# Four norm and mixing stages folded into the product keys' programs, and step sizes computed later

**Profile.** One profiled execution on the slowest core, in us unless ns is written; L12 is line 12 of the kernel. 1 busy time (PEld: TensorE's weight loads), 2 busy tenths in 40 slices (PEclk: granted clock), 3 DMA queues, 4 the chain that ended last, 5 costly groups with the idle time before them and its releaser, 6 DMA issues. The chain is left out here.

```text
span 1664.8 us, 30502 instructions
## 1 busy us (share of the span) xinstructions
PE 1179.6 (71%) x6877; PEld 713.0 (43%) x6882; DVE 1336.2 (80%) x6994; ACT 681.9 (41%) x1778; POOL 883.2 (53%) x1521
## 2 busy tenths in 40 slices
PE   4679985687777877868777777777777765633442
PEld 2134431232332323325667767776666652212221
DVE  4644555798998989946788888888888876799996
ACT  3521286647446465414333333333333332133331
POOL 1000010798998989943356655665665560144444
PEclk9879997789799898989555555555555557756665
DMA  3012130000000000035100000000000000000000
GB/s 92 7 35 66 43 89 9 2 1 0 1 0 1 0 1 0 1 84 91 11 0 6 6 0 6 0 6 6 0 6 0 6 1 7 1 4 6 7 6 7
DMA packets 75382, 25.59 MB, mean 15 GB/s; under 512 B 56916, under 2 KB 72774, under 8 KB 75110
## 3 DMA queue, kind: packets, MB, share of 16 engines
q1 hardware_dynamic: 75318, 24.93, 6.7%
HBM read 20.47 MB, written 4.19 MB: 15 GB/s over the span
## 5 line engine op out<-in xcount | busy, mean ns | idle before, releaser
L2506 DVE TENSOR_TENSOR_SCAN ls_st<-ls_a,ls_carry,ls_b_ps 128x512 f32<-128x512 f32 x192 | 234.4, 1262 | 27.8 <-ACT ls_a L2419 27.8
L2319 POOL TENSOR_TENSOR ls_qs<-ls_st,ls_qq 128x1024 f32<-128x1024 f32 x96 | 225.2, 2354 | 34.5 <-DVE ls_st L2506 20.2
L2358 PE MATMUL ls_y_ps<-ls_qs,top_ident 128*128 128x512 f32 x384 | 185.2, 629 | 6.8 <-POOL ls_qs L2319 6.8
L1790 ACT ACTIVATE tc_wb<-tc_state_ps 128x34 f32<-128x34 f32 x257 | 51.2, 199 | 324.2 <-PE tc_state_ps L1778 323.6
L2306 POOL TENSOR_TENSOR ls_a<-ls_sig,ls_nk 128x1024 f32<-128x1024 f32 x72 | 169.0, 2348 | 9.6 <-ACT ls_nk L2404 9.6
L2419 ACT ACTIVATE ls_a<-ls_a 128x1024 f32<-128x1024 f32 x96 | 100.9, 1055 | 160.2 <-POOL ls_a L2306 124.2
L1778 PE MATMUL tc_state_ps<-l1t_grad,l1t_up 128*64 128x17 f32 x1024 | 164.1, 268 | 0.0
L1778 PEld LDWEIGHTS tc_state_ps<-l1t_grad,l1t_up 128*64 128x64 f32 x1024 | 153.7, 227 | 0.0
L1766 PE MATMUL tc_p_ps<-tc_wb,l1t_ab 128*64 128x17 f32 x512 | 93.4, 263 | 75.5 <-DVE tc_wb L1866 72.3
L1632 POOL COPY l1t_raw<-l1t_kT 128x32 f32 (+1 forms) x66 | 13.8, 209 | 230.6 <-PE tc_state_ps L1778 230.6
L1759 PE MATMUL tc_p_ps<-tc_wb,l1t_kq 128*64 128x17 f32 x1024 | 108.1, 277 | 30.4 <-ACT tc_wb L1790 30.4
(11 more groups left out here) (448 smaller groups left out, 3589.8 us busy)
## 6 DMA issues: line engine op xcount, KB each, us to landing
l_moe_w<-in_moe_w SPq DMA_DIRECT2D x34, 192.0 KB, 2.4
turned_scratch<-tp_token SPq DMA_DIRECT2D x8, 256.0 KB, 3.2
l1t_rows<-turned_scratch SPq DMA_DIRECT2D x8, 256.0 KB, 5.3
emb_ids_i<-in_ids SPq DMA_DIRECT2D x1, 1024.0 KB, 4.9
l1t_raw<-in_cos SPq DMA_DIRECT2D x4, 256.0 KB, 3.5
l1t_tokens<-in_sin SPq DMA_DIRECT2D x4, 256.0 KB, 4.6
hidden_scratch<-l1t_zbar SPq DMA_DIRECT2D x8, 128.0 KB, 3.2
l1t_tokens<-hidden_scratch SPq DMA_DIRECT2D x8, 128.0 KB, 2.1
```

The lines of the kernel that those rows point to most:

```text
L2319: nc.gpsimd.tensor_tensor(qs[n % QS][:], st[n % ST][:], qq[:, 2 * p:2 * p + 2, :], ALU.mult).then_inc(S["qs_ready"], 1)
L2358: mm = nc.tensor.matmul(y_ps[:], ident[:], qs[n % QS][:, j, :], start=False, stop=(p == PAIRS_N - 1 and j == 1))
L2506: V.tensor_tensor_scan(st[n % ST][:, j, :], a_[p][:, j, :], b_ps[:, j, :], carry[:, k % NT, 2 * p + j:2 * p + j + 1], ALU.mult, ALU.add).t ...
```

**Timings so far.**

| What | Value |
|---|---|
| Median of three runs | 1666.93 us |
| Profiled execution: its own time / span | 1666.58 us / 1664.8 us |
| VectorE busy | 1336.2 us (80%) |
| TensorE busy | 1179.6 us (71%) |
| GpSimd busy | 883.2 us (53%) |
| ScalarE busy | 681.9 us (41%) |
| VectorE, sum over 128 x 512 in the finishing norm | 0.68 us |
| VectorE, product of 128 x 512 in the finishing norm | 0.69 us |
| VectorE, weighting a 50 x 128 tile in the product keys | 0.28 us |
| ScalarE, load of a function table | 1.28 us |

**Computes.**

```python
def layer_norm(x, w, b, eps=1e-06):
    mu = x.mean(-1, keepdims=True)
    var = jnp.mean((x - mu) ** 2, -1, keepdims=True)
    return (x - mu) * jax.lax.rsqrt(var + eps) * w + b
# ttt_linear, after 256 sequential steps over 8 tokens each
lr = jax.nn.sigmoid(einsum('bnkc,hdc->bhnkd', Xc, lr_w) + lr_b)     # step sizes
    out = xq + layer_norm(Z1_bar, gamma, beta)                      # finishing norm, per head
y = outs.transpose(1, 2, 0, 3, 4)...reshape(Bb, Ll, C)
c_hidden = layer_norm(y, pn_w, pn_b)                                # feature norm
# the mixer's end
z_long = h_red @ qnet_w.T
z_ttt = c_hidden @ qnet_w.T
gain = jax.nn.sigmoid(attn.max(-1) * 4.0 - 2.0)[..., None]          # one per token
out = z_long + gain * (z_ttt - z_long)
h = h + out
# product keys, on _layernorm(h)                                    # last norm
q = (x @ W_q).reshape(b, n, 2, HEADS, DIM_KEY)
sim = jnp.einsum('pbnhd,hkpd->pbnhk', q, keys)
sx, ix = jax.lax.top_k(sim[0], 16); sy, iy = jax.lax.top_k(sim[1], 16)
scores, pk_idx = jax.lax.top_k(all pairwise sums, 16)
h_ = gelu(einsum('bnd,bnhkd->bnhk', x, down_embed[pk_idx]))
h = h + jnp.einsum('bnhk,bnhkd->bnd', softmax(scores) * h_, up_embed[pk_idx])
```

**Modification.** The four stages between the recurrence and the product keys are no longer blocks of their own. The finishing norm is done chunk by chunk in the product keys' programs, and the feature norm, the mixing and the last norm are done with tokens on partitions, in units of 2, 2, 4, 4 and 4 token tiles: TensorE multiplies each tile by a matrix that holds both the mixing weights (gamma and centring folded in) and the centring alone, ScalarE squares and sums along the free dimension, and VectorE scales by one number per token. The first chunk is done before the first ranking, the second around the first two, and the third and fourth between the tiles 1 to 4 and 5 to 8. The similarities have one PSUM buffer (two banks) where they had two. The gain is kept as one number per token, and its broadcast over channels at the end of preparation is gone. In preparation the step sizes are computed after the second chunk's projection and turns, and the rows of the last chunk are loaded and scaled inside the recurrence. The recurrence prepares one group of four steps less. The diff, cut to its core:

```diff
-def product_keys(nc, weights, ident, xn, h, out):
-
+def product_keys(nc, weights, ident, ones_over_d, ttt, h, h_red, gcol, norm, qnet, qnet_loaded, nred, xn, hn, spare, out):
+
+    UNITS = ((0, 2), (2, 4), (4, 8), (8, 12), (12, 16))
+    CHUNK = (0, 0, 1, 2, 3)
...
-            buf[b]["sim"] = s.ps(f"sim{b}", [D, GROUPS, N_KEYS])
-        xd_ps, wt_ps = s.ps("xd", [CAND, CH]), s.ps("wt", [CAND, CH])
+        sim_ps = s.ps("sim", [D, GROUPS, N_KEYS])
+        xd_ps, wide_ps = s.ps("xd", [CAND, CH]), s.ps("wt", [D, CH])
+        wt_ps = wide_ps[0:CAND, :]
         out_ps = s.ps("out", [D, CH])
+        ev_ps, p_ps = s.ps("ev", [D, CH]), [s.ps(f"p{x}", [D, CH]) for x in range(2)]
...
+                turn_piece(sp, scratch, zbar, hidden, tokens_written, tokens_read, PIECES - 1)
...
+                def add_base(c):
+                    x = base[:, 4 * c:4 * c + 4, :]
+                    pool.wait_ge(S["xu_stored"], c + 1)
+                    P.tensor_tensor(x, x, gu[:], ALU.add).then_inc(S["base_added"], 1)
...
+                def banks_free(c):
+                    if c == 1:
+                        pe.wait_ge(S["xu_stored"], 1)
+                    elif c:
+                        pe.wait_ge(S["hn_ready"], UNITS[c][1])
+
+                def residual(c, bank):
+                    banks_free(c)
+                    for t in range(4):
+                        nc.tensor.matmul(bank[:, t * D:(t + 1) * D], h[:, tile(4 * c + t)], ident[:], start=(t == 0), stop=False,
+                                         skip_group_check=True)
+                        mm = nc.tensor.matmul(bank[:, t * D:(t + 1) * D], h_red[:, tile(4 * c + t)], qnet[:], start=False,
+                                              stop=(t == 3), skip_group_check=True)
+                    mm.then_inc(S["x_ready"], 1)
+
+                def difference(c, bank):
+                    banks_free(c)
+                    pe.wait_ge(S["nred_ready"], c + 1)
+                    for t in range(4):
+                        mm = nc.tensor.matmul(bank[:, t * D:(t + 1) * D], nred[:, tile(4 * c + t)], qnet[:], start=(t == 0),
+                                              stop=(t == 3), skip_group_check=True)
+                    mm.then_inc(S["u_ready"], 1)
...
+                def turn(c):
+                    pe.wait_ge(S["y_done"], c + 1)
+                    pe.wait_ge(S["ev_stored"], EV["turn", c])
+                    for q in range(4):
+                        mm = nc.tensor.transpose(ev_ps[:, q * D:(q + 1) * D], y[:, q * D:(q + 1) * D], ident[:])
+                    mm.then_inc(S["turned"], 1)
+
+                def project(u):
+                    pe.wait_ge(S["raw_ready"], CHUNK[u] + 1)
+                    if u == 0:
+                        pe.wait_ge(S["mixer_stored"], 1)
+                    elif u == 2:
+                        pe.wait_ge(S["hn_ready"], UNITS[1][1])
+                    elif u > 2:
+                        pe.wait_ge(S["xu_stored"], u)
+                    for t in range(*UNITS[u]):
+                        mm = nc.tensor.matmul(place(u, t), raw[:, tile(t)], mixer[:], start=(part(u, t) % 2 == 0),
+                                              stop=(part(u, t) % 2 == 1), skip_group_check=True)
+                    mm.then_inc(S["p_ready"], 1)
+
+                def turn_norm(u):
+                    lo, hi = UNITS[u]
+                    pe.wait_ge(S["xt_ready"], u + 1)
+                    pe.wait_ge(S["ev_stored"], EV["norm", u])
+                    for t in range(hi - lo):
+                        mm = nc.tensor.transpose(ev_ps[:, t * D:(t + 1) * D], xt[:, t, :], ident[:])
+                    mm.then_inc(S["norm_turned"], 1)
+
                 def sims(n):
-                    if n >= 2:
-                        pe.wait_ge(S["top1_done"], n - 1)
-                    sim = flat(buf[n % 2]["sim"][:])
+                    if n:
+                        pe.wait_ge(S["cut_a"], n)
+                    pe.wait_ge(S["ev_stored"], EV["norm", unit_of[n]] + 1)
+                    sim = flat(sim_ps[:])
                     for j in range(2):
                         mm = nc.tensor.matmul(sim[:, j * CH:(j + 1) * CH], xn[:, tile(n)], w[:, j * CH:(j + 1) * CH],
...
+                    if n == 0:
+                        turn(1)
+                    else:
                         turn_weights(n - 1)
-                    if n + 3 < TT:
-                        sims(n + 3)
-                    if n:
                         make_out(n - 1)
                     if n + 2 < TT:
                         down(n + 2)
+                    if n == 0:
+                        project(2)
+                    elif n == 1:
+                        turn_norm(2)
+                    if n in (1, 5):
+                        residual(2 + n // 5, p_ps[0])
+                        difference(2 + n // 5, p_ps[1])
+                    elif n in (2, 6):
+                        turn(2 + n // 6)
+                    elif n in (3, 7):
+                        project(3 + n // 7)
+                    elif n in (4, 8):
+                        turn_norm(3 + n // 8)
                 turn_weights(TT - 1)
...
+                def keep_mixed(c, x_bank, u_bank):
+                    act.wait_ge(S["x_ready"], c + 1)
+                    nc.scalar.activation(flat(base[:, 4 * c:4 * c + 4, :]), x_bank[:], ACT.Copy)
+                    act.wait_ge(S["u_ready"], c + 1)
+                    if c:
+                        act.wait_ge(S["base_added"], c)
+                    for t in range(4):
+                        i_ = nc.scalar.activation(gu[:, t, :], u_bank[:, t * D:(t + 1) * D], ACT.Copy,
+                                                  scale=gcol[:, 4 * c + t:4 * c + t + 1])
+                    i_.then_inc(S["xu_stored"], 1)
+
+                def deviation(u):
+                    lo, hi = UNITS[u]
+                    act.wait_ge(S["p_ready"], u + 1)
+                    for t in range(lo, hi):
+                        i_ = nc.scalar.activation(hidden[:, t, :], place(u, t)[:, D:], ACT.Square, accum_out=varx[:, t:t + 1])
+                    i_.then_inc(S["varx_done"], 1)
+                    act.wait_ge(S["varx_done"], u + 1)
+                    nc.scalar.activation(rx[:, lo:hi], varx[:, lo:hi], ACT.Sqrt, scale=1.0 / D,
+                                         bias=eps_a[:]).then_inc(S["rootx_done"], 1)
+
+                def last_deviation(u):
+                    lo, hi = UNITS[u]
+                    act.wait_ge(S["nm_ready"], u + 1)
+                    for t in range(lo, hi):
+                        i_ = nc.scalar.activation(hidden[:, t, :], hn[:, t, :], ACT.Square, bias=nm[:, t:t + 1],
+                                                  accum_out=varh[:, t:t + 1])
+                    i_.then_inc(S["varh_done"], 1)
+                    act.wait_ge(S["varh_done"], u + 1)
+                    nc.scalar.activation(rh[:, lo:hi], varh[:, lo:hi], ACT.Sqrt, scale=1.0 / D,
+                                         bias=eps_b[:]).then_inc(S["rooth_done"], 1)
+
+                def normalize(u):
+                    lo, hi = UNITS[u]
+                    act.wait_ge(S["nmr_ready"], u + 1)
+                    if u:
+                        act.wait_ge(S["norm_turned"], u)
+                    for t in range(lo, hi):
+                        i_ = nc.scalar.activation(xt[:, t - lo, :], hn[:, t, :], ACT.Identity, scale=rh[:, t:t + 1],
+                                                  bias=nmr[:, t:t + 1])
+                    i_.then_inc(S["xt_ready"], 1)
+                    act.wait_ge(S["norm_turned"], u + 1)
+                    nc.scalar.activation(xn[:, lo * D:hi * D], ev_ps[:, 0:(hi - lo) * D], ACT.Copy).then_inc(S["ev_stored"], 1)
+
+                act.wait_ge(S["eps_set"], 2)
+                square(0)
+                act.wait_ge(qnet_loaded, 16)
+                nc.scalar.activation(q_gamma[:], qnet[:], ACT.Copy, scale=gamma).then_inc(S["q_gamma_ready"], 1)
...
+                def variance(c):
+                    dve.wait_ge(S["sq_done"], c + 1)
+                    V.reduce_sum(var[:, c, :], by_head(sq[:]), AX_X).then_inc(S["var_done"], 1)
+
+                def scale_heads(c):
+                    dve.wait_ge(S["root_done"], c + 1)
+                    V.reciprocal(var[:, c, :], var[:, c, :]).then_inc(S["inv_done"], 1)
+                    dve.wait_ge(S["inv_done"], c + 1)
+                    if c:
+                        dve.wait_ge(S["turned"], c)
+                    V.tensor_tensor(by_head(y[:]), by_head(flat(hidden[:, 4 * c:4 * c + 4, :])),
+                                    var[:, c, :].unsqueeze(2).broadcast_to([D, CH // DH, DH]), ALU.mult).then_inc(S["y_done"], 1)
+
+                def add_q(c):
+                    dve.wait_ge(S["ev_stored"], EV["turn", c] + 1)
+                    V.tensor_tensor(raw[:, chunk(c)], scaled_y[:], qT[:, chunk(c)], ALU.add).then_inc(S["raw_ready"], 1)
+
+                def mixed(u):
```

(206 more changed lines are left out.)

202 lines of the change are left out of this document (75 added, 127 removed).

**Effect.** The kernel now needs 2.4% less time.

The kernel after takes 1625.51 us (median of 4, 1624.90 to 1627.09), the kernel before 1666.0 us beside it; the ratio is 0.9757, with a 95% interval of 0.9739 to 0.9775. The forecast was 1627 (1614 to 1643). The profiled execution after has a span of 1625.3 us against 1664.8.

A forecast was written before the change was run, and what follows sets the result against it. VectorE was taken to bound the product keys (busy 19.69 of 20 us), the stages ahead being latency. 1666.9 - 13.5 + 1 - 5 - 43 + 15 + 6 = 1627 us, range 1614 to 1643.

The forecast's parts named there:

- Preparation: Ahead of the recurrence: step-size matmuls moved behind the next turn (8 us) and the gain's broadcast dropped, together -13.5 us.
- Late rows inside the recurrence: The last rows load inside the recurrence, just before GpSimd needs them: +1 us.
- End of the recurrence: After the recurrence's last store, GpSimd's useless quad no longer delays sending the last piece: -5 us.
- Head: From the last piece's issue to the first ranking: only four token tiles readied first, 21 us against 63.6, so -43.
- VectorE's own work: Inside the product keys' full stage: VectorE's added passes, sums and small operations, 5 us for each of three later chunks, +15.
- Waits in the ranking: In the product keys: ScalarE's extra table loads, longer TensorE queue and one similarities bank stall ranking now and then, +6 us.
- The way to slower: Single bank and in-order detours make ranking wait some 4 us in each of 16 tiles: 64 instead of 6, 1685 us; slower 0.03.

**Why the prediction was right.**

The forecast was 1627 us and the time 1625.51. **The main cause is overlap.** Before, the finishing norm, the feature norm, the mixing and the last norm took 63.6 us between the recurrence and the first ranking, in which VectorE was busy for 36.5. Now this head takes 20.5 us: in it two of 16 token tiles are made ready and the next two all but their last scaling and turn. The other twelve follow inside the ranking, where their work on ScalarE and TensorE is nearly all hidden and that on VectorE is paid: the stretch from the first ranking to the end grew from 229.6 to 252.4 us while the head shrank by 43.2. The same operations all put ahead of the ranking, one chunk after the other, gave 1672.99 us, slower than the 1664.37 of the kernel before on the same chip, with a head of 86.6 us. The mechanism was the one forecast. That the total came within 1.5 us is in part luck: three of its terms were right for other reasons than those given.

- **Preparation, forecast -13.5.** 8 was to come from moving the step-size matmuls into time in which VectorE rotates, 5.5 from dropping the gain's broadcast. Measured -14.3. With the step-size matmuls put back alone preparation took 63.42 us against 56.89 (the kernel 1631.32). That is 6.5; with the sooner arrival of their weights in that run taken out, their order is worth 8.2 us, an estimate. The gain's broadcast and what follows the keys' last store gave 6.1, since the recurrence begins 0.45 us after that store and not 1.
- **Late rows inside the recurrence, forecast +1.** The last chunk's rows are now loaded and scaled there. Nothing: the recurrence took 567.27 us against 567.21. The term was a reserve for GpSimd coming late, and it did not.
- **End of the recurrence, forecast -5.** GpSimd no longer prepares a group of four steps that nothing uses. Measured -5.16, and with the unused group alone put back the same stretch took 5.41 us again instead of 0.25.
- **Head, forecast 21 us.** Its parts were 7, 10 and 2, which add to 19 and not to 21. Measured 20.46: 7.5 us from the issue of the last piece to the projection (7 said), 9.2 for the norms (10 said), 3.8 for the first similarities (2 said). The last was mis-sized: their matmuls ran at a granted clock of 0.50, as the last section shows. So the 21 was met by luck, a slip in the sum of 2 us standing for 1.8 us of matmuls at the lower clock.
- **VectorE's own work, forecast +15**, 5 us for each of three chunks. Measured +16.3 of busy time. The four operations over 128 columns that scale and add came to 1.13 us per chunk, as forecast. Left out was that an operation of VectorE is longer when it meets one of GpSimd. A product over 4 columns, once per chunk, took 0.84 us while GpSimd ran one over 400, and 0.16 in the run with all chunks ahead of the ranking, where GpSimd was idle. Two of three additions over 512 columns took 1.00 us instead of 0.69, with GpSimd at work too. That is 2.0 and 0.6 us, more than the excess; the rest of the term was sized too high by some 1.4 us, of which 0.68 is a sum of the second chunk that runs ahead of the ranking. No run changes this overlap alone. The Trainium skill, "VectorE: DVE Perf Modes", in the section on the TRN2 errata, says that an instruction of VectorE that reads SBUF pays a fixed extra latency, so that many small tiles pay it each time and a large one once. The trace agrees: four such operations over 128 columns in a row took 1.13 us, one pass over 512 took 0.69, though they are not the same operation.
- **Waits in the ranking, forecast +6.** Measured +6.5, and the number is near by luck, for the reasons given for it were mostly wrong. Three were named: ScalarE's table loads, the longer TensorE queue and one buffer for similarities. The buffer costs nothing in the steady tiles, whose period is 13.49 us against 13.50. The table loads cost at most the one wait of 0.88 us for ScalarE. The largest part, 4.12 us, is one wait ahead of the second tile. It does lie in TensorE's queue, but by order and not by length: TensorE's turn of the second unit stood in front of the second similarities and waited for two VectorE operations that stood behind the first ranking. With these moved ahead the wait fell to 0.68 us. Of the 3.4 us some 1.7 came back in the head and in later tiles, and the kernel took 1623.93, which can't be told from 1625.51. The other 1.5 us of the 6.5 stay unexplained.
- **Table loads.** In these stages ScalarE made 35 loads of 1283 ns where it had made 30; all five new ones stand before square roots, and Square, Identity and Copy brought none. The Trainium skill, "ScalarE: Activation LUTs", in the section on table sets, says that cheap functions such as copy and identity are in every set and that exp and sqrt are in different sets, so that going from one to the other is a load. The trace agrees with both: the exponential that follows such a square root has a load of its own.
- **The way to slower**, 4 us of waiting in each of 16 tiles, did not come about: a wait of that size occurred once.

**What to carry to other kernels.**

Where a stage is full on one engine and the stages ahead of it are chains of hand-overs, make only the first tiles ready and run the rest inside the full stage. What that costs is the busy time that it adds to the full engine (16.3 us here) and some waiting (6.5), and what it saves is most of the latency ahead (43.2). A form that suits this need not be faster by itself, as its 86.6 us against 63.6 show, with the chunks one after the other: it must put less on the full engine (22.5 us against 36.5). Then look in each in-order program for a small operation that stands behind a long one while another engine waits for it, and at block ends for work that nothing uses.

**What the runs showed of the hardware.**

The four matmuls of the first similarities took 3.78 us in the kernel after; those of the first two tiles in the kernel before took 1.95 and 1.98, those of its third and fourth 3.78 too. Busy time, clock and traffic around the first of them, after and before:

```profile
1364.00:1368.90 4.90, 1.23 (x7) 0.64 (x6) 1.89 (x10) 3.39 (x13) 0.00 (x0) 0.84 0.00 0
1368.90:1373.50 4.60, 4.37 (x6) 1.42 (x6) 0.62 (x5) 0.11 (x1) 0.00 (x0) 0.50 0.01 2
```

```profile
1425.00:1433.00 8.00, 5.38 (x16) 4.16 (x16) 3.93 (x3) 0.00 (x0) 0.00 (x0) 0.79 0.01 2
1433.00:1438.00 5.00, 4.57 (x12) 1.69 (x12) 2.77 (x22) 1.75 (x3) 0.00 (x0) 1.00 0.01 3
```

The granted clock was 0.50 (1.2 GHz) after and 1.00 (2.4 GHz) before. Ahead of it TensorE had been busy for 1.23 of 4.90 us after, waiting for the norms, and for 5.38 of 8.00 before. So the matmuls at the end of this chain of short hand-overs took 1.8 us longer.

Where one of these products or additions of VectorE met one of GpSimd, the one that started later took longer. A VectorE product over 4 columns, started behind a GpSimd product over 400, took 0.84 us instead of 0.16. In the rows below a VectorE addition over 512 columns, started behind a GpSimd one, took 1.00 us instead of 0.69, and the next of GpSimd, started behind that, took 1.32 us where the same one took 0.87 at 1461.26:

```profile
1443.51 1.26 POOL L957 TENSOR_TENSOR l1t_rows<-l1t_rows 128x512 f32<-128x512 f32 x1
1444.32 1.00 DVE L1318 TENSOR_TENSOR l1t_raw<-l1t_rows,l1t_qT 128x512 f32<-128x512 f32 x1
1444.73 1.32 POOL L978 TENSOR_TENSOR pk_shifted<-pk_cand,pk_top 128x400 f32<-128x400 f32 x1
...
1461.26 0.87 POOL L978 TENSOR_TENSOR pk_shifted<-pk_cand,pk_top 128x400 f32<-128x400 f32 x1
```

The start of preparation lay between 725.78 and 729.70 us in kernels whose text ahead of it is the same. A difference of a few microseconds between such kernels is therefore read from the stage, and not from the span.
